# Perceiver block: later loads for one token tile and the packed weights, three low query parts on GpSimd

## The diff under test

The load of token tiles 1 to 3 becomes tiles 1 and 2; tile 3 and the packed weights are loaded behind the copies of the first batch's stacked keys. The selector rows and the weight norms are issued behind the fourth context instead of ahead of it. ScalarE converts the value weights ahead of the first high queries. In the opening VectorE norms tile 2 and no longer begins to unpack; in slot 0 it does the statistics and the norm of tile 3, and six unpack pieces in groups 2 to 7 where five stood in groups 0 to 4. The low query parts of tiles 1 to 3 are GpSimd's instead of VectorE's, and slot 0 splits the third context in odd groups instead of even ones. A semaphore for the second load (second_x_loaded) is new.

```diff
...
@@ -376,25 +376,26 @@
                     sp.dma_start(cx[:, 0, c], first[:, c]).then_inc((*first_ctx, ctx_loaded[0])[c], 16)
                 sp.dma_start(wkv_raw[:, 1], xwv_d.rearrange("(p c) m -> p c m", c=C)).then_inc(wv_loaded, 16)
                 load_ctx(1, 0)
-                sp.dma_start(xs[:, 1:TILES], xf[:, 1:TILES]).then_inc(xs_loaded, 16)
+                sp.dma_start(xs[:, 1:3], xf[:, 1:3]).then_inc(second_x_loaded, 16)
                 sp.wait_ge(q_high, 1)
                 first_queries_part(sp, 0)
                 sp.wait_ge(q_mid, 1)
                 first_queries_part(sp, 1)
-                sp.dma_start(q3[:], q3_d.rearrange("(t p g) k -> p t (g k)", t=TILES, p=P)).then_inc(packed_loaded, 16)
                 sp.wait_ge(q_low, 1)
                 first_queries_part(sp, 2)
                 for part, done in enumerate((k_high, k_mid, k_low)):
                     sp.wait_ge(done, 1)
                     stack_keys(0, part)
+                sp.dma_start(xs[:, 3], xf[:, 3]).then_inc(xs_loaded, 16)
+                sp.dma_start(q3[:], q3_d.rearrange("(t p g) k -> p t (g k)", t=TILES, p=P)).then_inc(packed_loaded, 16)
                 sp.wait_ge(ctx_low, C)
                 load_ctx(2, 0)
+                sp.wait_ge(ctx_low, 2 * C)
+                load_ctx(3, 0)
                 for i in range(2):
                     sp.dma_start(kstack[STACK:ROWS, i].bitcast(I32), sel_d).then_inc(first_sel, 16)
                 sp.dma_start(wnorm[:].rearrange("p (t g) -> p t g", t=TILES),
                              norm_d.rearrange("(t p g) a -> p t (g a)", t=TILES, p=P)).then_inc(norm_loaded, 16)
-                sp.wait_ge(ctx_low, 2 * C)
-                load_ctx(3, 0)
 
             def slot(n, trip):
                 if not looped(trip):
@@ -492,6 +493,11 @@
                 wait(pool, mpart_mid, 2, m, half + 1, trip)
                 nc.gpsimd.tensor_tensor(mparts[:, half, 2], maxres[:, half], mparts[:, half, 1], ALU.subtract).then_inc(mpart_ready, 1)
 
+            def query_low(t):
+                pool.wait_ge(q_mid, t + 1)
+                nc.gpsimd.tensor_tensor(query_rows(2, t), xh[:, t].rearrange("p (r b t) -> p r b t", r=R, t=S),
+                                        query_rows(1, t), ALU.subtract).then_inc(q_low, 1)
+
             def low_queries():
 
                 for c in range(C):
@@ -517,8 +523,13 @@
                     key_parts(n + 1, trip)
                 if n == B - 1:
                     low_keys_values()
+                if not looped(trip) and n == 0:
+                    query_low(1)
+                    query_low(2)
                 if live(n, trip):
                     max_parts(n, 0, trip)
+                if not looped(trip) and n == 0:
+                    query_low(3)
                 if not looped(trip) and n == 1:
                     pool.wait_ge(unpacked, 1)
                     pool.wait_ge(norm_loaded, 16)
@@ -615,7 +626,11 @@
                         tile = m // BPT + trip
                         nc.scalar.activation(oT[:, tile, :, S * (m % BPT):S * (m % BPT) + S],
                                              o_cols.rearrange("p (r t) -> p r t", r=R), ACT.Copy).then_inc(oT_ready, 1)
-                    if g % 2 == 0 and live(n + 2, trip):
+                    if not looped(trip) and n == 0 and g in (1, 3):
+                        rows_turned(2 + g // 2)
+                    if not looped(trip) and n == 0 and g == 1:
+                        deviation1(slice(3, TILES))
+                    if g % 2 == (n == 0 and not looped(trip)) and live(n + 2, trip):
 
                         m, c = n + 2, g // 2
                         if c == 0:
@@ -643,8 +658,6 @@
                         wait(act, v_chunk, C, m, C, trip)
                         wait(act, v_transposed, 1, m, 0, trip)
                         nc.scalar.activation(vT[:], b_v[:], ACT.Copy).then_inc(vT_ready, 1)
-                    if not looped(trip) and n == 0 and g in (1, 3):
-                        rows_turned(2 + g // 2)
                     if not looped(trip) and n == 0 and g in (2, 4, 6):
                         query_high(g // 2)
                     if not looped(trip) and n == 0 and g in (3, 5, 7):
@@ -725,7 +738,7 @@
             def deviation1(tiles):
                 act.wait_ge(ln1_aggr, tiles.stop)
                 nc.scalar.activation(rstd[:, tiles], mv[:, tiles, 1], ACT.Ln, bias=eps[:]).then_inc(ln1_log, 1)
-                act.wait_ge(ln1_log, min(tiles.start, 2) + 1)
+                act.wait_ge(ln1_log, tiles.stop)
                 nc.scalar.activation(rstd[:, tiles], rstd[:, tiles], ACT.Exp, scale=-0.5).then_inc(ln1_rstd, 1)
 
             def rows_turned(t):
@@ -740,9 +753,9 @@
                 nc.scalar.activation(wkv_h[:, 0], wkv_raw[:, 0], ACT.Copy).then_inc(wk_high, 1)
                 for c in range(C):
                     context(0, c)
-                query_high(0)
                 act.wait_ge(wv_loaded, 16)
                 nc.scalar.activation(wkv_h[:, 1], wkv_raw[:, 1], ACT.Copy).then_inc(wv_high, 1)
+                query_high(0)
                 query_mid(0)
                 key_high(0, 0)
                 context(1, 0)
@@ -757,7 +770,7 @@
                 nc.scalar.activation(ident_h[:], ident[:], ACT.Copy).then_inc(identh_ready, 1)
                 deviation1(slice(1, 2))
                 rows_turned(1)
-                deviation1(slice(2, TILES))
+                deviation1(slice(2, 3))
 
             opening()
             slots(act, slot, 2)
@@ -800,14 +813,15 @@
                             wait(dve, mpart_res, 2, n - 2, g // HALF + 1, trip)
                         nc.vector.tensor_reduce(negmax[:, n % 2, g:g + 1], score_bank(n, g, trip)[:], AX, ALU.max, negate=True).then_inc(max_ready, 1)
                     if not looped(trip) and n == 0 and g == 0:
-                        dve.wait_ge(ln1_rstd, 3)
-                        normalise1(range(2, TILES))
+                        dve.wait_ge(xs_loaded, 16)
+                        statistics(range(3, TILES))
+                    if not looped(trip) and n == 0 and g == 1:
+                        dve.wait_ge(ln1_rstd, TILES)
+                        normalise1(range(3, TILES))
                     if not looped(trip) and n == 0 and g in (2, 4, 6):
                         query_residue(g // 2)
-                    if not looped(trip) and n == 0 and g in (3, 5, 7):
-                        query_low(g // 2)
-                    if not looped(trip) and n == 0 and g < 5:
-                        unpack(g + 1)
+                    if not looped(trip) and n == 0 and g > 1:
+                        unpack(g - 2)
                     if splits_keys(n, g, trip):
 
                         key_residue(n + 1, trip)
@@ -892,14 +906,15 @@
                 nc.vector.tensor_tensor(kparts[:, 0, 2], kres[:], kparts[:, 0, 1], ALU.subtract).then_inc(k_low, 1)
                 context(1, 1)
                 context(1, 2)
-                dve.wait_ge(xs_loaded, 16)
+                dve.wait_ge(second_x_loaded, 16)
                 statistics(range(1, 2))
                 context(1, 3)
                 copy_values(0, b_t, 0)
                 dve.wait_ge(ln1_rstd, 2)
                 normalise1(range(1, 2))
-                statistics(range(2, TILES))
-                unpack(0)
+                statistics(range(2, 3))
+                dve.wait_ge(ln1_rstd, 3)
+                normalise1(range(2, 3))
 
             def residual(t, norm):
 
```

More of the change, by code:

```diff
@@ L217, in perceiver @@
         row_bank = (b_c[1], b_x, b_t, b_t)
-        names = """wk_loaded wv_loaded consts_loaded ident_loaded x_loaded xs_loaded xwq_loaded first_sel sel_loaded packed_loaded norm_loaded
+        names = """wk_loaded wv_loaded consts_loaded ident_loaded x_loaded second_x_loaded xs_loaded xwq_loaded first_sel sel_loaded packed_loaded norm_loaded
             wk_high wv_high wk_split wv_split first_queries identh_ready ones_ready ctx_high ctx_low k_summed v_chunk k_high k_res
@@ L231, in perceiver @@
         sems = {name: sem(name) for name in names.split()}
-        (wk_loaded, wv_loaded, consts_loaded, ident_loaded, x_loaded, xs_loaded, xwq_loaded, first_sel, sel_loaded, packed_loaded, norm_loaded,
+        (wk_loaded, wv_loaded, consts_loaded, ident_loaded, x_loaded, second_x_loaded, xs_loaded, xwq_loaded, first_sel, sel_loaded, packed_loaded, norm_loaded,
          wk_high, wv_high, wk_split, wv_split, first_queries, identh_ready, ones_ready, ctx_high, ctx_low, k_summed, v_chunk, k_high, k_res,
```

## The program it belongs to

```python
def reference(x, ctx_4096, ...):
    # x (16, 32, 512), ctx_4096 (16, 512, 512), 32 query heads, 8 key heads, head width 16
    x = x + _L0_xattn_ref(_layernorm(x), ctx_4096, ctx_4096, Wq, Wk, Wv, Wo)
    x = x + _L0_attn_ref(_layernorm(x), Wq, Wk, Wv, Wo)          # rotary, causal
    x = x + _L0_ffn_ref(_layernorm(x), weight_q3, weight_norm, bias)  # 3-bit weights unpacked
    return x
# inside the cross attention
q, k, v = query @ Wq, key @ Wk, value @ Wv
probs = softmax(q k^T * scale)
out = (probs @ v) @ Wo
```

## Baseline

| | before |
|---|---|
| time, median of 3 | 315.84 us (315.63 to 318.88) |
| profiled execution: its time | 318.12 us |
| profiled execution: its span | 316.3 us |
| TensorE busy | 302.3 us (96%) |
| VectorE busy | 223.4 us (71%) |
| ScalarE busy | 187.5 us (59%) |
| GpSimd busy | 109.0 us (34%) |
| mean DMA rate | 131 GB/s |

### One profiled run, no edit

How to read it: one execution, slowest core, us unless ns; L and a number is a source line. 1 busy time by engine, 2 the same in 40 slices (tenths; PEclk the granted TensorE clock), 3 DMA queues, 4 the chain that set the end, 5 groups by cost and what they waited for, 6 DMA issues and landing times.

```text
span 316.3 us, 7974 instructions
## 1 busy us (share of the span) xinstructions
PE 302.3 (96%) x2763; PEld 224.0 (71%) x2763; DVE 223.4 (71%) x392; ACT 187.5 (59%) x373; POOL 109.0 (34%) x199
## 2 busy tenths in 40 slices
PE   8986998999999999999999999989999998999995
PEld 3766985777777787777777777765668667865764
DVE  2684699877967877877877878756664299757452
ACT  3552337687777868767876776869557122344320
POOL 1110306834233233233252242336512427652320
PEclk9997999999999999999999999999999999999999
DMA  6999307667467376375475597775000000000002
GB/s 234 387 213 277 103 2 186 166 162 218 121 176 216 97 206 199 89 228 181 97 232 174 115 225 185 192 217 172 0 3 2 4 7 6 9 6 6 14 23 99
DMA packets 38235, 41.50 MB, mean 131 GB/s; under 512 B 19088, under 2 KB 33424, under 8 KB 35856
## 3 DMA queue, kind: packets, MB, share of 16 engines
q1 hardware_dynamic: 38064, 41.06, 46.8%
q10 hardware_dynamic: 144, 0.07, 0.1%
HBM read 24.07 MB, written 1.05 MB: 79 GB/s over the span
## 4 chain that ended last, share of the span: by engine, by line
PE 76%; DVE 6%; DMA 6%; SPq 5%; ACT 3%; issue 2%; POOL 1%; ACTq 0%; DVEq 0%
PE b_d L1029 9%; PE b_c L1105 8%; PE b_s L1067 5%; PE b_k L1004 4%; PE b_k L1005 4%; PE b_v L1004 4%; PE b_v L1006 4%; PE b_k L1006 4%; PE b_v L1005 4%; PE b_c L1052 4%; PE b_x L1067 4%; DMA kstack<-kparts 3%; SPq L362 3%; DMA cx<-in_ctx_dram 3%; PE b_t L1038 2%
## 5 line engine op out<-in xcount | busy, mean ns | idle before, releaser
L604 ACT ACTIVATE region<-b_c 128x512 f32<-128x512 f32 x128 | 74.7, 598 | 37.6 <-PE b_c L1105 19.1
L801 DVE TENSOR_REDUCE negmax<-b_s 128x1 f32<-128x512 f32 x72 | 49.6, 689 | 42.3 <-PE b_s L1067 41.7
L1105 PEld LDWEIGHTS b_c<-qstack,kstack 108*128 108x128 bf16 x512 | 32.4, 98 | 26.3 <-ACT region L604 13.8
L1105 PE MATMUL b_c<-qstack,kstack 108*128 108x128 bf16 x512 | 50.2, 221 | 0.0
L822 DVE TENSOR_TENSOR cT_l<-cx,cT_h 128x512 fp32r<-128x512 f32 x56 | 42.9, 765 | 4.2 <-ACT cT_h L624 3.8
L624 ACT ACTIVATE cT_h<-cx 128x512 fp32r<-128x512 f32 x56 | 35.2, 628 | 6.1 <-DMA cx<-in_ctx_dram 6.1
L487 POOL TENSOR_TENSOR mwide<-negmax,zeros 128x4 bf16<-128x4 f32 x32 | 6.8, 212 | 92.8 <-DVE negmax L801 92.8
L801 DVE TENSOR_REDUCE negmax<-b_x 128x1 f32<-128x512 f32 x56 | 38.1, 680 | 0.3 <-PE b_x L1067 0.3
L1004 PE MATMUL b_k<-cT_h,wkv_h 128*128 128x512 f32 x64 | 36.2, 565 | 1.4 <-DVE kres L786 0.8
L1004 PE MATMUL b_v<-cT_h,wkv_h 128*128 128x512 f32 x64 | 35.0, 546 | 0.7 <-POOL wkv_l L568 0.7
L1067 PE MATMUL b_s<-kstack,qstack 96*128 96x512 bf16 x72 | 27.9, 387 | 5.3 <-DMA kstack<-kparts 4.0
(11 more groups left out here) (361 smaller groups left out, 607.4 us busy)
## 6 DMA issues: line engine op xcount, KB each, us to landing
cx<-in_ctx_dram SPq DMA_DIRECT2D x15, 1024.0 KB, 5.5
kstack<-kparts SPq DMA_DIRECT2D x96, 128.0 KB, 3.8
qstack<-region SPq DMA_DIRECT2D x72, 32.0 KB, 1.9
region<-in_L_xattn_Wq_dram SPq DMA_DIRECT2D x1, 1024.0 KB, 5.1
cx<-in_ctx_dram SPq DMA_DIRECT2D x4, 256.0 KB, 7.8
cx<-in_L_xattn_Wo_dram SPq DMA_DIRECT2D x1, 1024.0 KB, 10.2
cx<-in_L_attn_Wq_dram SPq DMA_DIRECT2D x1, 1024.0 KB, 6.4
region<-in_L_attn_Wo_dram SPq DMA_DIRECT2D x1, 1024.0 KB, 5.9
```

What stands on the lines that cost most here:

```text
L604: nc.scalar.activation(pT[:, g], b_c[g % 2][:].rearrange("p (a n) -> p a n", a=KT), ACT.Exp, scale=SCALE).then_inc(exp_ready, 1)
L801: nc.vector.tensor_reduce(negmax[:, n % 2, g:g + 1], score_bank(n, g, trip)[:], AX, ALU.max, negate=True).then_inc(max_ready, 1)
L1105: last = nc.tensor.matmul(b_c[g % 2][:, P * a:P * a + P], kstack[0:ROWS, m % 4, g, P * a:P * a + P], qstack[0:ROWS, g, m % 4], start=True, ...
```

## Expected

Until the first scores, transfers bound the kernel; late in the slot, VectorE. Keys 1.5 plus clock 1.2 put TensorE 2.7 us earlier; less 1.4 on VectorE leaves about 1.3 us: 314.6 us, from 312.6 to 316.8.

## Timing with the edit

Run time went up by 0.6%.

| | before | changed |
|---|---|---|
| time, median of 20 runs each | 316.73 us | 318.87 us |
| lowest run | 315.25 us | 317.37 us |
| ratio to before, 95% interval | | 1.006 (1.0036 to 1.0084) |
| profiled execution: time, span | 318.12, 316.3 us | 318.32, 316.5 us |

The change makes the kernel slower by 0.6%, about 2 us.

A forecast was written before the change was run, and what follows sets the result against it.

The forecast's parts named there:

- The keys come about 1.5 us earlier because less is loaded ahead of them: Opening: 256 KB tile and 96 KB weights leave the key copies' way, 1.2 us at 284 GB/s plus a little for short rows.
- Another 1.2 us come back from the clock, so that TensorE is 2.7 us ahead late in slot 0: Behind the first scores: most of a 1.7 us clock loss returns, about 1.2 us; with 1.5 us from keys, 2.7 us.
- VectorE takes 1.4 us more in the late groups: Slot 0, group 6 maximum to third batch's key residue: a 0.6 us query part leaves, two unpack pieces enter; 1.4 us more.
- The way to the other side that the forecast named, at 317.0 us: TensorE idles some 3 us before the third context's last chunk, clock falls again, GpSimd's low parts slow unpacking: 317.0 us.
- Later slots keep what is won or lost: Slots after the first, bound by TensorE, keep the gain of about 1.3 us.

## Looking back

### Why the prediction was wrong

The forecast was a gain of 1.2 us, to 314.6 us, counted from a median of three runs (315.84 us). Measured was a loss of 0.6% (318.87 against 316.73 us, medians of 20).

The main cause is the order of VectorE's work late in slot 0. The change puts the last two unpack pieces, and the maximum of group 7, between the maximum of group 6 and the last low chunk of the third context. VectorE's way to that chunk grows from 2.49 to 5.16 us, TensorE waits 3.32 us for it instead of 0.64, and the granted clock is 0.79 in the next stretch. With nothing but the unpack pieces moved up into the groups 2 to 5, the changed kernel went from a ratio of 1.006 to 0.9997; it keeps every other part of the change, so together these cost nothing that its interval (0.9954 to 1.004) shows. With the late unpack pieces and the odd context groups put into the kernel before, and nothing else, that kernel became 1.5% slower, and TensorE waited 3.94 us for the chunk (VectorE kept its low query parts there, which adds to it).

**The keys come about 1.5 us earlier because less is loaded ahead of them: held, on eight profiles.** Over the profiles with the two loads ahead of the key copies the first scores started at 23.29, 23.57, 25.24 and 26.26 us, with the loads behind them at 22.36, 22.92, 23.02 and 23.60. The means are 24.59 and 22.98 us, 1.6 us apart. Two single executions can stand anywhere from -0.3 to 3.9 us apart. From the end of the last key copy's issue to the first scores it took 2.69, 2.81, 4.47 and 5.57 us with the loads ahead, and 1.82, 1.88, 1.92 and 2.09 us with the loads behind: what got shorter is the transfer, as the forecast said, and not the chain of issues.

**Another 1.2 us come back from the clock, so that TensorE is 2.7 us ahead late in slot 0: true beside one profile, not of the kernel.** The slow restart that the forecast counted on getting back was read from one profile, of an execution 1.4 us above its median. Beside that one the changed kernel begins the maximum of group 6 3.40 us earlier (42.36 against 45.76 us). A second profile of the kernel before, the fastest of ten executions at 316.14 us, has the first scores at 23.29 us and a clock of 1.00 behind them: there was nothing to give back in it, and the changed kernel is ahead of it by 0.37 us at the first scores and by 0.86 us at the maximum of group 6. Between these two lie the others: 13 of 25 executions of the kernel before have a mean clock of 0.995 or less, as the first profile has, and 12 one of 0.998 or more. Of the changed kernel's 20 executions one has 0.998 and the others 0.995 or less.

**VectorE takes 1.4 us more in the late groups: about the right work, counted up to the wrong operation.** This is the step that turned a gain into a loss. The forecast counted VectorE's work from the maximum of group 6 to the key residue of the third batch. That stretch took 6.09 us in the second profile of before and 8.42 us after the change; 0.77 us of the 8.42 are idle, in which VectorE waits for scores that TensorE makes late, so the work itself grew by 1.6 us. But TensorE needs the last low chunk of the third context ahead of that residue, and the move of the context to odd groups put the chunk behind the maximum of group 7 and behind the last unpack piece: the way to the chunk alone grew by 2.7 us. TensorE began to project it 1.82 us later than in the second profile of before, at 47.58 against 45.76 us, although it had come to the wait earlier. Even beside the first profile only 0.71 of the 3.40 us were left there (48.29 us), and the first product with the values came 0.15 us later (62.27 against 62.12 us).

**The way to the other side that the forecast named, at 317.0 us, is what happened, except for GpSimd.** It had TensorE idle some 3 us before the last chunk of the third context, the clock fall a second time, and GpSimd's low query parts slow the unpacking. TensorE does idle there, and the clock does fall. With ten matmuls of zeros in that wait the clock stayed at 1.00 and the first product with the values started at 61.37 instead of 62.27 us. So of the 2.70 us by which that product is later than in the second profile of before, about 1.8 are the wait and 0.9 the clock, as these single executions show it; in the times the zeros gave back 0.1%, within overlapping intervals. The Trainium skill, in "TensorE: Matmul & The Clock Gate", section "HAM oscillation — how this bites in real kernels", tells of a kernel whose waits for data send the matmuls behind them back to the slow clock; the trace agrees, with score matmuls of 0.63 instead of 0.38 us behind the wait. GpSimd's low parts did not slow the late unpacking: the last pieces took 0.65, 0.61 and 1.21 us, and 0.63, 0.64 and 1.21 us before.

**Later slots keep what is won or lost: held in most.** From the first product on the second profile of before takes 254.7 us and the changed kernel 254.2. Of the 2.70 us lost by then, 2.2 us are left in the spans; the medians are 2.1 us apart.

What stays open: why the opening differs by 3 us from execution to execution of one kernel, what the clock behind the late wait costs in the time, and what the odd groups cost by themselves. With even groups put back into the changed kernel the wait for the chunk fell to 1.92 us, but a wait of 1.59 us for a key residue came up earlier, the clock still fell to 0.79, and the time did not fall.

### What to carry to other kernels

Work that is moved off an early wait lands somewhere: list, for each later operation that another engine waits for, what now stands in front of it on its own engine, and price it up to that operation and not up to a later one. The faster opening was worth nothing here, since VectorE had no slack at the next meeting point: the unpack pieces fit ahead of it, where VectorE idled 0.85 to 1.34 us before each maximum of the groups 3 to 6, and from the maximum of group 6 to the chunk there was no gap. With that put right the next wait came up, 1.01 us for the third batch's stacked keys, and the time was that of the kernel before (ratio 0.9997). A loss read from one profile should be compared with that execution's place among the times before it is counted as a gain to be had.

### What the runs showed of the hardware

The length of TensorE's wait did not tell by itself whether the clock fell. It was 0.71 in the stretch behind a wait of 3.24 us for the keys (first profile of before) and 1.00 behind one of 3.34 us at the same place (changed kernel, loads put back); behind waits of 3.32 and 3.94 us for the chunk it was 0.79 and 0.81 over a stretch of 8 us, and behind one of only 1.92 us (changed kernel, context back in even groups) it was 0.79 too.

VectorE's split of a context chunk took 0.68 us alone and 1.32 us beside GpSimd's third low part, in the changed kernel with the unpack pieces earlier (from 44.48 us, with GpSimd's instruction from 44.11 us):

```profile
44.11 1.16 POOL L498 TENSOR_TENSOR region<-region 128x512 bf16<-128x512 f32 x1 [3.61 <-ACT region L736]
```

The Trainium skill, in "GPSIMD Engine Reference", section "1. Specifications", says that GpSimd shares its SBUF interfaces with VectorE and contends with VectorE's instructions that have two SBUF inputs. The split reads two SBUF tiles, and the trace agrees; the maxima, which read PSUM, kept their 0.68 us, also one that lies wholly beside a GpSimd instruction (53.55 us, beside one from 53.15 to 54.64 us, in the first profile of before).
